# A four-layer adapter kernel on one core: sums of x moved to VectorE, first gate and up tiles reordered

**Profiler page.** How to read it: one execution, slowest core, us unless ns; L and a number is a source line. 1 busy time by engine, 2 the same in 40 slices (tenths; PEclk the granted TensorE clock), 3 DMA queues, 4 the chain that set the end, 5 groups by cost and what they waited for, 6 DMA issues and landing times.

```text
span 298.0 us, 4208 instructions
## 1 busy us (share of the span) xinstructions
PE 278.7 (94%) x1333; PEld 229.8 (77%) x1333; DVE 207.5 (70%) x287; ACT 133.9 (45%) x198; POOL 159.5 (54%) x238
## 2 busy tenths in 40 slices
PE   7999998999829987999999999999999999999993
PEld 5677786878628765888888888888888878888881
DVE  2786966978787496687877878875749649556343
ACT  4743515324663564366356536535347345333202
POOL 0134479971577256844864674435699843544200
PEclk9999999999968999799999999999999999999998
DMA  6956873514400013423423443001974231314003
GB/s 171 397 156 182 226 212 94 149 63 123 104 0 0 0 45 112 146 79 87 145 83 102 126 123 121 29 0 41 246 183 130 75 100 41 96 48 175 0 0 141
DMA packets 18815, 32.41 MB, mean 109 GB/s; under 512 B 5354, under 2 KB 7018, under 8 KB 18410
## 3 DMA queue, kind: packets, MB, share of 16 engines
q1 hardware_dynamic: 17898, 30.65, 35.2%
q0 software_dynamic: 896, 1.51, 2.0%
HBM read 29.53 MB, written 4.85 MB: 115 GB/s over the span
## 4 chain that ended last, share of the span: by engine, by line
PE 63%; POOL 4%; DVE 2%; ACT 1%; issue 1%; DVEq 0%; ACTq 0%; POOLq 0%
PE bank L423 18%; PE bank L424 17%; PE bank L425 17%; PE bank L435 5%; PE bank L442 4%; POOL t_raw L1357 2%; PE bank L755 1%; POOL wraw L1357 1%; POOL s L1445 1%; POOL s L1447 1%; PE bank L762 1%; ACT s L869 0%; DVE actv L1034 0%; POOL wraw L1419 0%; DVE t_stack L1034 0%
## 5 line engine op out<-in xcount | busy, mean ns | idle before, releaser
L1445 POOL TENSOR_TENSOR s<-s,s 128x512 f32<-128x512 f32 x11 | 15.7, 1429 | 49.8 <-ACT s L883 49.8
L423 PE MATMUL bank<-actv,dns 128*128 128x512 f32 x88 | 34.5, 392 | 0.0
L424 PE MATMUL bank<-actv,dns 128*128 128x512 f32 x88 | 34.5, 392 | 0.0
L425 PE MATMUL bank<-actv,dns 128*128 128x512 f32 x88 | 34.2, 389 | 0.0
L1034 DVE TENSOR_TENSOR dns<-dn_raw,dns 128x512 fp32r<-128x512 f32 x22 | 16.0, 726 | 22.2 <-ACT dns L779 22.1
L779 ACT ACTIVATE dns<-dn_raw 128x512 fp32r<-128x512 f32 x22 | 13.8, 629 | 31.2 <-PE bank L425 23.7
L1357 POOL TENSOR_TENSOR wraw<-wraw 128x256 f32<-128x256 f32 x33 | 27.1, 836 | 0.9
L423 PE MATMUL bank<-xb,ws 128*128 128x512 f32 x44 | 18.8, 426 | 8.6 <-ACT s L869 8.6
L1034 DVE TENSOR_TENSOR ws<-wraw,ws 128x1792 fp32r<-128x1792 f32 x11 | 22.2, 2022 | 5.5 <-ACT ws L779 5.5
L779 ACT ACTIVATE ws<-wraw 128x1792 fp32r<-128x1792 f32 x11 | 18.7, 1701 | 14.3 <-POOL wraw L1357 13.7
L1405 POOL CAST adn<-adn_raw 128x64 fp32r<-128x64 f32 x22 | 8.7, 395 | 25.9 <-PE bank L435 25.9
(11 more groups left out here) (187 smaller groups left out, 777.0 us busy)
## 6 DMA issues: line engine op xcount, KB each, us to landing
wraw<-in_w SPq DMA_DIRECT2D x22, 256.0 KB, 2.9
gs_raw<-b_tiles SPq DMA_DIRECT2D x44, 128.0 KB, 2.7
dn_raw<-in_w SPq DMA_DIRECT2D x22, 256.0 KB, 2.8
x_sum<-in_xt SPq DMA_DIRECT2D x8, 256.0 KB, 6.7
out_t<-x_sum SPq DMA_DIRECT2D x8, 256.0 KB, 2.3
b_tiles<-in_l2b SPq DMA_DIRECT2D x8, 176.0 KB
w_raw<-in_w SPq DMA_DIRECT2D x4, 256.0 KB, 6.6
w_raw<-in_w SPq DMA_DIRECT2D x1, 1024.0 KB, 9.0
```

The lines of the kernel that those rows point to most:

```text
L423: nc.tensor.matmul(psum, w_hi_, x_hi_, start=start, stop=False, skip_group_check=True)
L424: nc.tensor.matmul(psum, w_hi_, x_lo_, start=False, stop=False, skip_group_check=True)
L425: return nc.tensor.matmul(psum, w_lo_, x_hi_, start=False, stop=stop, skip_group_check=True)
L1445: nc.gpsimd.tensor_tensor(s5, s5, s7, ALU.add).then_inc(s57_done, 1)
```

**Starting point.**

| | value |
|---|---|
| median of 3 runs | 297.23 us (296.46 to 299.05) |
| profiled execution, own time | 299.86 us |
| profiled execution, span | 298.0 us |
| mean granted TensorE clock | 0.980 |
| TensorE busy | 278.7 us, 94% |
| VectorE busy | 207.5 us, 70% |
| ScalarE busy | 133.9 us, 45% |
| GpSimd busy | 159.5 us, 54% |

**Computes.**

```python
def reference(x, ids...):                      # x: 8 x 128 x 512, fp32
    x = x + base0 + 2.0 * gated_lora(x)        # L0: x @ W.T and eight experts of rank 16, the best two gated
    x = x + x @ W1.T + b1 + 2.0 * lora1(x)     # L1: one adapter of rank 16 for each batch
    # L2, width F = 1376 (11 tiles of 128, the last padded)
    gate = x @ W_gate.T + 0.5 * (x @ A_gate.T) @ B_gate.T
    up   = x @ W_up.T   + 0.5 * (x @ A_up.T)   @ B_up.T
    act  = silu(gate) * up
    x = x + act @ W_down.T + 0.5 * (act @ A_down.T) @ B_down.T
    x = x + (x @ B3.T) @ A3.T                  # L3: an adapter alone
    return x
```

**Patch.**

- The eight sums of x (T1 to T4) are made on VectorE instead of GpSimd, in another order (`SUMS`); the operands are split in another order (`SPLITS`).
- In layer 1 the adapter of a block comes directly behind the block (the first behind the second block). The product of x with the stacked gate and up adapters (`t_of_x`, first half) moves from between the blocks of layer 1 to behind p1(0) and p1(1). `p5` of tile 0 uses the same bank and waits for `tgu_masked`.
- In tiles 0 and 1 the products are reordered, the adapter products stand apart from p2 and p3, and the kept copies `s5` and `s7` have a second buffer for tile 1.
- From tile 2 on each product waits for the reader of its own bank, not for the whole tile.
- In the down product three of the four blocks of the second half's first tile come ahead of the first half's adapter.
- GpSimd gathers the down adapters behind `place_agu`, and makes the weight sums two tiles ahead.

```diff
@@ -56,8 +56,8 @@
 
 PAIRED = (0, 2, 1, 3)
 
-SPLITS = ("B12_0", "B22_0", "T1_0", "B12_1", "T1_1", "B22_1", "T3_0", "T2_0", "T2_1", "T3_1", "T4_0", "T4_1")
-SUMS = ("T1_0", "T2_0", "T3_0", "T4_0", "T1_1", "T2_1", "T3_1", "T4_1")
+SPLITS = ("B12_0", "B22_0", "T1_0", "B12_1", "T1_1", "B22_1", "T3_0", "T3_1", "T2_0", "T2_1", "T4_0", "T4_1")
+SUMS = ("T1_0", "T2_0", "T3_0", "T1_1", "T3_1", "T2_1", "T4_0", "T4_1")
 
 U0, U1, G0, G1, S1, S2, S3, S4 = range(8)
 
@@ -97,7 +97,8 @@
         gs = at("gs", 160, 2 * GS, F32R).rearrange("p (s n) -> p s n", s=2)
         gs_raw = at("gs_raw", 168, 2 * GS, F32).rearrange("p (s n) -> p s n", s=2)
         tgu_stack = at("tgu_stack", 176, 4 * HT, F32R).rearrange("p (h g t) -> p h g t", h=2, g=2)
-        s5, s7, u2, g1, silu0 = (at(n, 186 + 2 * i, HT, F32) for i, n in enumerate(("s5", "s7", "u2", "g1", "silu0")))
+        s5_0, s7_0, u2, g1, silu0 = (at(n, 186 + 2 * i, HT, F32) for i, n in enumerate(("s5_0", "s7_0", "u2", "g1", "silu0")))
+        s5_1, s7_1 = at("s5_1", 80, HT, F32), at("s7_1", 82, HT, F32)
         s1 = (at("s1_0", 184, HT, F32), at("s1_1", 203.5, HT, F32))
 
         w0_split = at("w0_split", 116, 2 * KD * D, F32R)
@@ -550,16 +551,13 @@
                              True).then_inc(block_done, 1)
 
                 for j, o in enumerate(order):
-                    if h == 1 and j == 2:
-                        pe.wait_ge(agu_placed, 1)
-                        pe.wait_ge(x_lo, KD * 3)
-                        t_of_x(bank[BANK_TGU[0]], agu_stack, 0, lambda k, c: xb[:, c, k, :]).then_inc(tgu_done, 1)
                     pe.wait_ge(x_added, added(u - 1, o))
                     for k in range(KD):
                         product(bank[BANK_OUT + o][:], w1v[:, 0, k, blk(o)], w1v[:, 1, k, blk(o)], *x_of(u, k), k == 0, False)
+                    if j == 1:
+                        adapter1(order[0])
                     if j > 0:
-                        adapter1(order[j - 1])
-                adapter1(order[KD - 1])
+                        adapter1(o)
 
 
 
@@ -593,69 +591,88 @@
             def p1(f):
                 pe.wait_ge(w_lo, f + 1)
                 if f >= 2:
-                    pe.wait_ge(act_done, 2 * (f - 1))
+                    pe.wait_ge(silu0_done, f - 1)
                 elif f == 1:
                     pe.wait_ge(x_added, added(3, BANK_P1))
                 seventh(f, BANK_P1, G0, lambda i: (xb[:, 0, i, :], xb[:, 1, i, :]), True).then_inc(p1_done, 1)
 
             def p5(f):
-                if f == 1:
+                if f >= 2:
+                    pe.wait_ge(gate1_done, f - 1)
+                elif f == 1:
                     pe.wait_ge(x_added, added(3, BANK_P5))
                 seventh(f, BANK_P5, S1, named("T1"), True).then_inc(p5_done, 1)
 
             def p7(f):
+                if f >= 2:
+                    pe.wait_ge(up0_done, f - 1)
                 seventh(f, BANK_P7, S3, named("T3"), True).then_inc(p7_done, 1)
 
             def p6(f):
-                if f == 1:
+                if f >= 2:
+                    pe.wait_ge(up1_done, f - 1)
+                elif f == 1:
                     pe.wait_ge(x_added, added(3, BANK_P6))
                 seventh(f, BANK_P6, S2, named("T2"), True).then_inc(p6_done, 1)
 
             def p2(f):
                 pe.wait_ge(s1_kept, f + 1)
                 seventh(f, BANK_P1, G1, lambda i: (xb[:, 0, 2 + i, :], xb[:, 1, 2 + i, :]), False)
-                pe.wait_ge(gs_lo, f + 1)
-                adapt(f, BANK_P1, 0, 0).then_inc(gate0_done, 1)
 
             def p3(f):
                 pe.wait_ge(s5_kept, f + 1)
                 seventh(f, BANK_P5, S4, named("B22"), False)
-                adapt(f, BANK_P5, 1, 0).then_inc(gate1_part, 1)
 
             def p4(f):
                 pe.wait_ge(s7_kept, f + 1)
                 seventh(f, BANK_P7, U1, named("T4"), False)
                 adapt(f, BANK_P7, 0, 1).then_inc(up0_part, 1)
 
+            def gate0_adapter(f):
+                pe.wait_ge(gs_lo, f + 1)
+                adapt(f, BANK_P1, 0, 0).then_inc(gate0_done, 1)
+
+            def gate1_adapter(f):
+                adapt(f, BANK_P5, 1, 0).then_inc(gate1_part, 1)
+
             def up1_adapter(f):
                 pe.wait_ge(u2_done, f + 1)
                 adapt(f, BANK_P6, 1, 1).then_inc(up1_part, 1)
 
             p1(0)
             p1(1)
-            pe.wait_ge(tgu_hi, TGU_HI)
-            pe.wait_ge(tgu_lo, 1)
+            pe.wait_ge(agu_placed, 1)
+            pe.wait_ge(x_lo, KD * 3)
+            t_of_x(bank[BANK_TGU[0]], agu_stack, 0, lambda k, c: xb[:, c, k, :]).then_inc(tgu_done, 1)
             p2(0)
             p2(1)
             split_wait("T1_1")
+            pe.wait_ge(tgu_masked, 1)
             p5(0)
             p5(1)
+            pe.wait_ge(tgu_hi, TGU_HI)
+            pe.wait_ge(tgu_lo, 1)
+            gate0_adapter(0)
+            gate0_adapter(1)
             split_wait("B22_1")
             pe.wait_ge(x_added, added(3, 3))
             t_of_x(bank[BANK_TGU[1]], agu_stack, 1,
                    lambda k, c: split_of(("B12_0", "B12_1", "B22_0", "B22_1")[k])[c]).then_inc(tgu_done, 1)
+            p3(0)
+            p3(1)
             split_wait("T3_1")
             p7(0)
+            split_wait("T2_1")
             p6(0)
-            p6(1)
             pe.wait_ge(tgu_hi, 2 * TGU_HI)
             pe.wait_ge(tgu_lo, 2)
-            p3(0)
+            gate1_adapter(0)
             split_wait("T4_1")
             p4(0)
+            p7(1)
             up1_adapter(0)
-            p7(1)
-            p3(1)
+            p6(1)
+            gate1_adapter(1)
             p4(1)
             up1_adapter(1)
             for f in range(2, NF):
@@ -664,7 +681,9 @@
                 p7(f)
                 p6(f)
                 p2(f)
+                gate0_adapter(f)
                 p3(f)
+                gate1_adapter(f)
                 p4(f)
                 up1_adapter(f)
 
@@ -715,11 +734,15 @@
             for m in range(1, NF):
                 down_t(m)
                 down_blocks(m)
+            pe.wait_ge(dn_lo, NF + 1)
+            pe.wait_ge(act_lo, NF + 1)
+            for o in range(KD - 1):
+                down_block(NF, o)
             pe.wait_ge(bdn_lo, 1)
             t_stacked(4)
             for o in range(KD):
                 down_adapter(0, o)
-            down_blocks(NF)
+            down_block(NF, KD - 1).then_inc(down_done, 1)
             down_t(NF)
             for m in range(NF + 1, TILES - 2):
                 down_t(m)
@@ -851,7 +874,7 @@
                 if f < 2:
                     sc.wait_ge(block_done, 2 * KD)
                 else:
-                    sc.wait_ge(up1_part, f - 1)
+                    sc.wait_ge(up0_part, f - 1)
                 hi(ws[:, s, 0], wraw[:, s, 1:8].rearrange("p j n -> p (j n)")).then_inc(w_hi, 1)
 
             def split_gs(f):
@@ -870,17 +893,17 @@
 
             def keep_s5(f):
                 sc.wait_ge(p5_done, f + 1)
-                if f >= 1:
+                if f >= 2:
                     sc.wait_ge(up1_done, f)
-                nc.scalar.activation(s5, bank[BANK_P5 + 4 * (f % 2)][:], ACT.Copy).then_inc(s5_kept, 1)
+                nc.scalar.activation((s5_0, s5_1)[f == 1], bank[BANK_P5 + 4 * (f % 2)][:], ACT.Copy).then_inc(s5_kept, 1)
 
             def keep_s7(f):
                 sc.wait_ge(p7_done, f + 1)
                 if f == 0:
                     sc.wait_ge(split_lo, len(SPLITS))
-                else:
+                elif f >= 2:
                     sc.wait_ge(s57_done, f)
-                nc.scalar.activation(s7, bank[BANK_P7 + 4 * (f % 2)][:], ACT.Copy).then_inc(s7_kept, 1)
+                nc.scalar.activation((s7_0, s7_1)[f == 1], bank[BANK_P7 + 4 * (f % 2)][:], ACT.Copy).then_inc(s7_kept, 1)
 
             def silu_0(f):
                 sc.wait_ge(gate0_done, f + 1)
@@ -943,35 +966,34 @@
             split_x(1, range(KD))
             stack_t(2)
             split_w(0)
-            split_x(2, [0])
+            split_x(2, [0, 1])
             split_w(1)
-            split_x(2, [1])
+            split_x(2, [2, 3])
             stack_t(3)
-            split_x(2, [2, 3])
             split_gs(0)
             split_gs(1)
             split_operand("B12_0")
-            stack_tgu(0)
             split_operand("B22_0")
             split_operand("T1_0")
             split_operand("B12_1")
             split_operand("T1_1")
+            keep_s1(0)
             split_operand("B22_1")
+            keep_s1(1)
             split_operand("T3_0")
-            keep_s1(0)
+            split_operand("T3_1")
+            stack_tgu(0)
             split_operand("T2_0")
             split_operand("T2_1")
-            split_operand("T3_1")
-            keep_s1(1)
+            keep_s5(0)
+            keep_s5(1)
             split_operand("T4_0")
             split_operand("T4_1")
             silu_0(0)
-            keep_s5(0)
             stack_tgu(1)
             keep_s7(0)
             silu_1(0)
```

(92 more changed lines are left out.)

**Predicted.** TensorE was taken to bound the kernel, through its idle time around tiles 0 and 1. From 297.2 us, 15.2 us of removed waits and slow stretches came off and 4 us went back: 286 us, range 282.5 to 292.5 us.

**After the run.** The edit saved 3.7% of the run time.

| | before | after |
|---|---|---|
| median | 298.09 us (4 runs, 296.46 to 299.05) | 286.49 us (4 runs, 285.87 to 288.15) |
| ratio after to before | | 0.9625, 95% interval 0.9559 to 0.9692 |
| span of the profiled execution | 298.0 us | 284.8 us |
| mean granted TensorE clock | 0.980 | 0.995 |
| TensorE busy | 278.7 us, 94% | 274.4 us, 96% |

The change made the kernel 11.6 us faster.

What follows compares the result with a forecast made beforehand.

Steps and rivals of the forecast that it cites:

- The waits around tiles 0 and 1, the down adapter's wait and the slow stretches go: TensorE's waits for s1 (8.6 us), s5 (1.0) and down adapter (1.0) vanish, with slow-clock losses of 2.1 and 1.3 us.
- Weight sums two tiles ahead remove the late weights in tile 2: Tile 2: making weight sums two tiles ahead removes the second wait for s1, about 2.1 us.
- The 1.3 us for a slow clock behind this wait: Tile 2: estimated 1.3 us lost to a shorter slow stretch behind the second wait for s1, to be regained.
- The shorter GpSimd queue brings the layer-1 adapter forward, 1.2 us: Layer 1: with less work queued on GpSimd, TensorE's 1.2 us wait for the stacked adapter goes.
- A new wait of 2 to 3 us in front of p5, about 4 us with a slow clock: Tile 0: p5 waits for a mask behind some seventeen VectorE operations, four to six slowed; about 4 us lost in all.
- The net: Whole kernel: 297.2 us less 15.2 us of gains plus 4 us given back, 286 us.
- the give-back that did not come: Tile 0: the 4 us added to the forecast for a new wait at p5 and the slow stretch behind it.
- the first sum: Gains around tiles 0 to 2 and at the down adapter, without the layer-1 adapter: 8.6 + 1.0 + 1.0 + 2.1 + 1.3 us.
- the early stage: Layer 1, ahead of tile 0: a gain of 1.2 us from the stacked adapter coming sooner.
- the start: Whole kernel before the change: 297.2 us, the time from which the forecast's gains were taken.
- The strongest way to the other side: Tiles 0 and 1: VectorE limits, seventeen operations slowed 0.75 us each, wait about 13 us, ending about 300 us; no separate chance.

**Why the prediction was right, and where its steps missed.**

**The main cause.** TensorE's 6.5 us wait between p1 and p2 of tile 0, with the slow clock behind it, had two causes one behind the other: ScalarE copied s1 too late in its order, and the operands T1 to T4 came too late, because GpSimd made the sums of x slowly (1.3 to 1.7 us each, against 0.68 us for most of them on VectorE) and slowed VectorE's splits meanwhile (up to 1.8 us instead of 0.68 us). Applied to the kernel before, the earlier copies alone took it from 299.18 to 296.38 us, and a 3.3 us wait for T3 appeared; the sums on VectorE alone gave 297.17 against 298.00 us, within the noise, and a 5.0 us wait for the copy stayed. Both together gave 291.80 against 298.43 us: 6.6 us, where 3.6 us would be the sum of the two. From the start of layer 1's second half to the end of tile 2 the two together took 8.3 us less, of the 13.4 us that the whole change takes from that part of the trace. TensorE's waits fell by 4.9 us in it and the loss to the slow clock by about 3.8 us, which is 0.4 us more than the whole; 1.7 us of the clock's part, in tile 2, may be chance. In the other direction, the changed kernel with the sums alone back on GpSimd took 290.18 us, and that part of its trace 3.5 us more.

**"The waits around tiles 0 and 1, the down adapter's wait and the slow stretches go": right.** They were summed as 8.6 + 1.0 + 1.0 + 2.1 + 1.3 = 14.0 us. In the traces that part took 13.4 us less and the down adapter's wait of 1.05 us is gone: 14.5 us. The waits for the copy of s5 and for the down adapter, 1.0 us each, stayed in all three kernels that had only the sums or the copies of s1 changed, and are gone in all five that had the other edits. Which edit freed the copy of s5, the second buffer or the new order, no run separates, nor was the reordered down product tried alone.

**"Weight sums two tiles ahead remove the late weights in tile 2": right.** With one tile ahead the changed kernel waited 2.3 us at the same place again. The 1.3 us for a slow clock behind this wait was too small for the trace that it was read from, where TensorE worked at 0.50 for 3.4 us, about 1.7 us lost; and it is no fixed price, since behind the 2.3 us the clock stayed at 1.00.

**"The shorter GpSimd queue brings the layer-1 adapter forward, 1.2 us": wrong in sign.** The wait for the adapter went, but GpSimd's casts and weight sums moved forward too, beside VectorE's gating. Four copies of 128x128 took 2.84 us instead of 0.64 us, TensorE waited 2.6 us for them, and layer 1's second half began 1.56 us later. With the gathers put back ahead of that work the copies took 0.64 us, the wait was gone, and the second half began 2.3 us sooner, of which 1.1 us reached the end. The trace of the changed kernel is even a mild one: three others with the gathers in the same place waited 2.6 to 2.8 us there and then ran at 0.50 for 3.4 us. The prediction looked at what GpSimd's work waited for, not at what its new time would lie beside. And the 1.2 us was hardly there to be won: in four traces of kernels with the same code up to this point the wait was 1.2, 0.5, 1.4 and 0 us.

**"A new wait of 2 to 3 us in front of p5, about 4 us with a slow clock": did not come.** VectorE finished the mask at 83.7 us, half a microsecond before TensorE got there at 84.2 us. Two of VectorE's operations in that chain were slowed by GpSimd, not four to six, since GpSimd's weight sums for tile 3 lay at 75.4 to 79.4 us and it was idle afterwards. The price was right where it could be seen: with the sums back on GpSimd, two splits took 3.45 us, TensorE waited 2.2 us for this mask and its clock stood at 0.64 for 4.7 us, about 3.9 us in all. And the margin is thin: in the run with the gathers put back, where TensorE was 2.3 us earlier, a wait of 0.6 us showed there.

**The net.** 297.2 - 15.2 + 4 = 286 us met 286.49 us by luck, as misses on both sides cancelled. Too high by 4 us was the give-back that did not come, and by 0.5 us the first sum. Too low by 2.8 us was the early stage, a loss of 1.6 us where a gain of 1.2 us had been booked, and by 2.7 us the start: the waits were read from an execution of 299.86 us and taken from the median of 297.2 us. 286 - 4 - 0.5 + 2.8 + 2.7 = 287.0 us, and the profiled execution took 286.94 us.

**Moving the product with the gate and up adapters** from between the blocks of layer 1 to behind p1 was folded into the sum without a price. Put back, it cost 1.0 us between the same two points, 0.7 us of it in waits.

**The strongest way to the other side** was VectorE as the limit through both tiles, with all seventeen of its operations slowed, at about 300 us. In the changed kernel two were slowed. The same mechanism showed where the sums stood on GpSimd again, but at 2.2 us of wait and not 13 us.

**What to carry to other kernels.**

A long wait can hide a second limit of nearly the same size: before a fix is priced by the wait that the trace shows, work out from the timelines when the next operand would be ready with that wait gone. Fixes that each look worth little alone may be worth much together, so judge them in pairs where they act on the same chain. Take the start of the sum from the same execution as its terms. When work is moved off a queue, price what the rest of that queue will now lie beside, and not only what it was waiting for.

**What the runs showed of the hardware.**

- A VectorE operation with both inputs in SBUF was often slowed by GpSimd arithmetic at the same time; one that reads PSUM was not. From the kernel before:

```profile
79.27 1.77 DVE L1034 TENSOR_TENSOR xc<-t_raw,xc 128x512 fp32r<-128x512 f32 x1
80.44 1.71 POOL L1357 TENSOR_TENSOR t_raw<-x_sum,t_raw 128x512 f32<-128x512 f32 x1
80.96 0.74 DVE L1097 SCALAR_TENSOR_TENSOR x_sum<-bank,bias_sb,x_sum 128x512 f32<-128x512 f32 x1
```

  The first takes 0.68 us where GpSimd is idle, the last 0.74 us either way. Over the whole trace of the kernel before, 128x512 operations with two SBUF inputs took 0.68 to 0.70 us with GpSimd idle and 0.69 to 1.79 us, half of them up to 0.74 us, when they lay wholly beside its arithmetic; those with a PSUM input never took over 0.75 us. The slowing went the other way too: in the kernel after, two such operations at 64.7 and 65.9 us took 0.68 us each, while three GpSimd operations that began at 64.65 us took 3.65 us together, where three of the same took 2.22 us at 37.3 us. The Trainium skill, "SBUF — State Buffer", section "SBUF: two separate sides", says that VectorE operations with two SBUF inputs, or in a two-port mode, and GpSimd's share one pair of ports, which one of them holds for a whole instruction. The traces agree with that rule: SBUF inputs are slowed, the PSUM input is not. On small copies the cost was large for their size: 0.71 us instead of 0.16 us each, more than four times, beside GpSimd operations of about 0.7 us.
- GpSimd issuing DMAs did not slow VectorE's small operations. In the kernel before it issued a gather every 1.16 us between 32.6 and 41.3 us, and the 21 operations of the gating from 32.2 to 36.7 us took 0.16 to 0.19 us each; in the kernel after, the last three of them lay beside its arithmetic and took 0.66 to 0.69 us.
- Waits of about the same length were followed by either clock level. Ten times in these traces TensorE waited 2.05 to 2.85 us; in seven its granted clock then stood at 0.50 for some 3.4 us, about 1.7 us lost, and in three it stayed at 1.00. Behind 2.05 us in tile 2 it fell in the kernel before and in two made from it, and stayed in the third; behind 2.6 us for the gates it stayed in the changed kernel and fell with the sums back on GpSimd. So a clock term behind a short wait is a chance and not a fixed price; behind 3.3, 5.0 and 6.5 us the clock was at 0.50 each time.
